# A transformer layer on one core: 56 columns of picks, value copies on ACT, the mix norm folded into the residual, chunk 5's shared expert moved

### Which function is being tuned?

```python
# x: 4 x 1024 tokens of 128
def attn(x):                                   # x = layernorm(dense)
    xg = nystrom_attention(x)                  # 8 heads of 64
    enc = xg[0] + x
    scores = (enc @ wq) @ (enc @ wk).T / sqrt(32)          # of batch 0
    contrib = adj_vals * scores[0][adj_rows, adj_cols]     # 16384 edges
    alpha = softmax(segment_sum(contrib, adj_rows))
    value = x @ wv_w + wv_b
    xl = alpha[:, None] * value
    sw = sigmoid(-xl) ** 2
    return xl * 2 * sw + 2 * enc * (1 - sw)
def ffn(x):                                    # 8 experts, 2 per token
    combine = top2_softmax(x @ gate_w.T)
    y = sum_e combine[e] * (gelu(x @ W1[e] + b1[e]) @ W2[e] + b2[e])
    return y + gelu(x @ sW1 + sb1) @ sW2 + sb2             # shared expert
x = x + layernorm(attn(layernorm(x)))          # the mix norm, first residual
out = x + layernorm(ffn(layernorm(x)))
```

### Which lines change?

1. KE, the columns that are picked on the chip, goes from 48 to 56: seven groups instead of six, and 72 gathers instead of 80.
2. The value's bias is added by a matmul of one row into PSUM, and ACT copies the value out (`value_copy`) at the head of a group; VectorE's `value_add` is gone.
3. ACT's `mix_norm` is gone. VectorE's `skip` multiplies by the reciprocal deviation and adds the residual in one instruction per tile. The shift is left out there and added in `root3` to the last norm's shift.
4. The first two `xsT_copy` stand ahead of `skip(1)`.
5. The shared expert and the result of chunk 5 move from the joint before part 2 and from beside the last tiles to behind the last tile.

```diff
-    KE = EC * 3 // 8
+    KE = EC * 7 // 16
...
-        JOINTS = {T1 - 1: (1, 2), T2 - 1: (3, 4, 5)}
+        JOINTS = {T1 - 1: (1, 2), T2 - 1: (3, 4)}
+        LATE = range(CHUNK0[NP] - 3, CHUNK0[NP])
...
-        for c, n in enumerate((T1 + 17, T2 + 16, T2 + 20, T3 + 10, T3 + 14, T3 + 18)):
+        for c, n in enumerate((T1 + 17, T2 + 16, T2 + 20, T3 + 10, T3 + 14)):
...
+            def value_copy(c):
+                act.wait_ge(s["value_in_psum"], c + 1)
+                act.copy(value[:, c * CW:(c + 1) * CW], PS[:, 7, :]).then_inc(s["value_ready"], 1)
...
             for g in range(NG):
+                for c in values_at(g):
+                    value_copy(c)
                 if g + 2 < NG:
...
-            def mix_norm(c):
...
                     shared_gelu(4)
                     shared_copy(3)
-                    shared_gelu(5)
                     shared_copy(4)
-                    mix_norm(6)
-                    mix_norm(7)
-                    shared_copy(5)
...
-            c = CHUNK0[NP] - 2
+            c = LATE[0]
             shared_gelu(c)
             shared_copy(c)
             shared_gelu(c + 1)
             last_norm(c)
             shared_copy(c + 1)
             out_store(c)
+            shared_gelu(c + 2)
             last_norm(c + 1)
+            shared_copy(c + 2)
             out_store(c + 1)
+            last_norm(c + 2)
+            out_store(c + 2)
...
             def skip(c):
-                dve.wait_ge(s["mix_normed"], c + 1)
-                ds.done(dve.tensor_tensor(x[:, chunk(c), :], yy[:, c % 2], x[:, chunk(c), :], ALU.add))
+                ds.wait()
+                for t in range(c * CH, (c + 1) * CH):
+                    i = dve.scalar_tensor_tensor(x[:, t, :], yy[:, c % 2, t % CH, :], root[:, 0, t:t + 1], x[:, t, :],
+                                                 ALU.mult, ALU.add)
+                ds.done(i)
                 moments(lambda t: x[:, c * CH + t, :], mvx, c)
...
-                dve.scalar_tensor_tensor(shiftf[:, chunk(c)], mvf[:, chunk(c), 0], -1.0, root[:, 2, chunk(c)], ALU.mult, ALU.mult)\
+                ds.done(dve.scalar_tensor_tensor(shiftf[:, chunk(c)], mvf[:, chunk(c), 0], -1.0, root[:, 2, chunk(c)], ALU.mult, ALU.mult))
+                dve.tensor_tensor(shiftf[:, chunk(c)], shiftf[:, chunk(c)], shiftm[:, chunk(c)], ALU.add)\
...
             root1(1)
-            skip(1)
             xsT_copy(0)
             xsT_copy(1)
+            skip(1)
...
             def value_step(c):
                 after(pe, s["value_ready"], c)
+                pe.matmul(PS[:, 7, :].rearrange("p (t d) -> p t d", t=CH), combT[CH * E:CH * E + 1, 0, :],
+                          spread(wvb_sb[CH * E:CH * E + 1, :].unsqueeze(1), 1, CH), start=True, stop=False)
...
                     shared_up(3)
                     shared_up(4)
                     shared_down(3)
-                    shared_up(5)
                     shared_down(4)
-                    shared_down(5)
...
-            for c in range(CHUNK0[NP] - 2, CHUNK0[NP]):
+            for c in LATE:
                 shared_up(c)
                 shared_down(c)
```

More of the change, by code:

```diff
@@ L307, in sandwich_kernel @@
             fills_made pads_stored
-            th_done sw_ready mix_stats mix_normed x2_ready x2T_in_psum x2T_copied logits_in_psum
+            th_done sw_ready mix_stats x2_ready x2T_in_psum x2T_copied logits_in_psum
             gap_ready share_ready assign_ready pos_in_psum index_ready owner_ready comb_ready misc_in_psum misc_copied
@@ L370, in sandwich_kernel @@
                    ("weigh", "mix", "spread1", "root1", "skip", "root2", "norm2", "turn", "logits", "rank", "locate", "misc",
-                    "shared", "gathered", "root3", "added", "gate", "normed", "last_normed", "stored")}
+                    "shared", "gathered", "root3", "added", "gate", "last_normed", "stored")}
         def step_at(name, *pairs):
@@ L393, in sandwich_kernel @@
         step_at("root1", (13, 2), (T1 + 6, 3), (T2 - 1, 4))
-        step_at("normed", (T1 + 7, 5))
         step_at("root2", (1, 1), (T1 - 1, 2), (T1 + 9, 3), (T2 + 3, 4))
@@ L796, in gate @@
                     act.wait_ge(s["alpha_ready"], 2)
+                    act.wait_ge(s["value_ready"], NT // CH)
                 if c >= 2:
@@ L886, in beside_tiles @@
                     x2T_copy(c)
-                for c in beside2["normed"][n]:
-                    mix_norm(c)
                 for c in beside2["last_normed"][n]:
@@ L904, in _ @@
             gate(1)
-            mix_norm(0)
             gate(2)
@@ L910, in _ @@
             misc_copy(0)
-            mix_norm(1)
-            mix_norm(2)
             shared_copy(0)
@@ L919, in _ @@
                     shared_gelu(1)
-                    mix_norm(3)
                     shared_gelu(2)
                     shared_copy(1)
-                    mix_norm(4)
                     shared_copy(2)
@@ L1132, in _ @@
             dve.wait_ge(s["bc_copied"], 2)
[L1133 to L1137, removed]
             def pick(g):
@@ L1176, in _ @@
                 row_onehots(g * EC // NG, (g + 1) * EC // NG)
-                for c in values_at(g):
-                    value_add(c)
                 dots(g)
@@ L1236, in weigh @@
             def weigh(c):
+                if c == 0:
+                    dve.wait_ge(s["value_ready"], NT // CH)
                 for t in range(CH):
@@ L1691, in value_step @@
                     m = pe.matmul(PS[:, 7, t * P:(t + 1) * P], xT[:, tile * P:(tile + 1) * P], wv_sb[:],
-                                  start=True, stop=True)
+                                  start=False, stop=(t == CH - 1))
                 m.then_inc(s["value_in_psum"], 1)
@@ L1711, in _ @@
             pe.wait_ge(s["qkp_ready"], TB // 2)
+            pe.wait_ge(s["fills_made"], 2)
             for g in range(NG):
@@ L1734, in _ @@
             m.then_inc(s["araw_in_psum"], 1)
-            pe.wait_ge(s["fills_made"], 2)
             pe.wait_ge(s["ffn_loaded"], 16 * (1 + 2 * CH + 2 + E))
```

### What does the profiler show before the change?

One profiled execution on the slowest core, in us unless ns is written; L12 is line 12 of the kernel. 1 busy time (PEld: TensorE's weight loads), 2 busy tenths in 40 slices (PEclk: granted clock), 3 DMA queues, 4 the chain that ended last, 5 costly groups with the idle time before them and its releaser, 6 DMA issues.

```text
span 608.5 us, 13017 instructions
## 1 busy us (share of the span) xinstructions
PE 476.4 (78%) x4432; PEld 399.7 (66%) x4432; DVE 338.6 (56%) x1358; ACT 245.1 (40%) x668; POOL 213.3 (35%) x235
## 2 busy tenths in 40 slices
PE   2589899894964976207798989788999899998970
PEld 2476667353864966204698679786589898997740
DVE  4884821405895693665856445656436373257434
ACT  1424432253110200142356546536555466556522
POOL 3000000006777777104106322057317640275171
PEclk9968999995886986556798989979999899998995
DMA  9590000051000000603355426525227587795121
GB/s 253 143 287 22 1 1 0 1 241 36 3 3 2 4 3 3 174 2 100 116 161 153 125 62 197 168 90 163 79 68 218 177 246 207 213 255 148 53 52 47
DMA packets 75777, 65.04 MB, mean 107 GB/s; under 512 B 10161, under 2 KB 60602, under 8 KB 75714
## 3 DMA queue, kind: packets, MB, share of 16 engines
q1 hardware_dynamic: 52290, 47.64, 26.7%
q0 software_dynamic: 6656, 8.44, 5.0%
q10 hardware_dynamic: 16768, 8.13, 4.5%
HBM read 41.63 MB, written 22.55 MB: 105 GB/s over the span
## 4 chain that ended last, share of the span: by engine, by line
PE 51%; DVE 30%; issue 6%; ACT 5%; POOL 3%; DMA 2%; SPq 1%; POOLq 0%; ACTq 0%; DVEq 0%
PE PS L1816 9%; PE PS L1827 8%; DVE oht L1142 4%; PE PS L1788 4%; POOL yg L633 3%; PE PS L1799 3%; DVE onehot L1162 3%; PE PS L1700 2%; PE PS L1653 2%; PE PS L1571 2%; PE PS L1523 2%; DVE sh L1350 2%; DVE st L1210 2%; PE PS L1703 2%; ACT fin L867 1%
## 5 line engine op out<-in xcount | busy, mean ns | idle before, releaser
L857 ACT ACTIVATE gT<-PS,biasT 128x128 f32<-128x128 f32 x368 | 103.9, 368 | 69.2 <-PE PS L1816 69.2
L605 POOL DMA_INDIRECT gathered<-scores,idx x80 | 81.2, 1014 | 115.7 <-DMA scores<-dstage 91.7
L1816 PE MATMUL PS<-xsT,w1t 128*128 128x128 f32 x736 | 105.4, 290 | 15.2 <-issue 7.8
L1816 PEld LDWEIGHTS PS<-xsT,w1t 128*128 128x128 f32 x736 | 95.9, 204 | 19.0 <-issue 18.8
L621 POOL DMA_INDIRECT sorted<-X,pos_i x64 | 64.9, 1015 | 105.4 <-DVE pos_i L1313 86.4
L1827 PE MATMUL PS<-w,gT 128*128 x736 | 99.8, 281 | 0.5 <-ACT gT L857 0.5
L633 POOL DMA_INDIRECT yg<-result,pos_i x64 | 61.2, 957 | 107.5 <-issue 57.4
L1827 PEld LDWEIGHTS PS<-w,gT 128*128 128x128 f32 x736 | 92.6, 198 | 0.8 <-issue 0.7
L1340 DVE COPY yt<-PS 128x256 f32<-128x256 f32 (+1 forms) x48 | 19.7, 411 | 69.8 <-PE PS L1827 67.7
L1700 PE MATMUL PS<-qkp,oht 128*128 128x32 bf16 x1152 | 37.1, 179 | 0.0
L1700 PEld LDWEIGHTS PS<-qkp,oht 128*128 128x128 bf16 x1152 | 34.4, 98 | 1.9
(11 more groups left out here) (276 smaller groups left out, 737.4 us busy)
## 6 DMA issues: line engine op xcount, KB each, us to landing
w1t<-in_L_ffn_W_dram SPq DMA_DIRECT2D x92, 256.0 KB, 3.3
xs<-sorted SPq DMA_DIRECT2D x44, 128.0 KB
result<-yt ACTq DMA_DIRECT2D x44, 128.0 KB, 2.3
scores<-dstage SPq DMA_DIRECT2D x8, 512.0 KB, 2.6
sorted<-zeros SPq DMA_DIRECT2D x2, 1472.0 KB, 12.8
x<-in_L_attn_dense_dram SPq DMA_DIRECT2D x4, 512.0 KB, 6.5
w<-in_L_ffn_W_dram SPq DMA_DIRECT2D x8, 256.0 KB
out_dram<-fin ACTq DMA_DIRECT2D x8, 256.0 KB, 3.0
```

The lines of the kernel that those rows point to most:

```text
L605: pool.indirect_dma_start(gathered[:, j:j + 1], None, table, bass.IndirectOffsetOnAxis(ap=idx[:, j:j + 1], axis=0))\
L857: i = act.activation(gT[:, n % 3, f, :], PS[:, up_bank("tile", n), f * P:(f + 1) * P], ACT.Gelu, bias=biasT[:, f, n:n + 1])
L1816: m = pe.matmul(PS[:, up_bank("tile", n), f * P:(f + 1) * P], w1t[:, n % WS, f * P:(f + 1) * P], xsT[:, g % 2, n - PAIRS[g][0], :], start= ...
```

### What were the times without the change?

| | |
|---|---|
| time, 3 runs | 612.22 us median (610.57 to 612.56) |
| profiled execution | 610.22 us, its span 608.5 us |
| busy PE / DVE / ACT / POOL | 476.4 / 338.6 / 245.1 / 213.3 us |
| mean granted TensorE clock | 0.879 |
| PE busy, clock at 230 to 245 us | 10.47 of 15 us, 0.70 |
| PE waiting for the value add (L1135) at 140 to 250 us | 21.6 us in 5 waits |
| last shared expert on PE | its last matmuls (L1801) run 588.18 to 589.30 us |

### What happened to the run time?

Run time went down by 3.1%.

The kernel after took 593.02 us, median of 4 runs (590.89 to 594.04); the kernel before, beside it, 612.39 us, median of 4. The ratio is 0.9685, 95% interval 0.9652 to 0.9718. The profiled execution took 592.82 us with a span of 591.1 us, so 17.4 us of the gain can be followed in the two traces. First, lines of the page of the kernel after: the busy times, the granted clock in 40 slices, and the shares of the chain that ended last.

What follows compares the result with a forecast made beforehand. The prediction took VectorE as the picks' long chain and, in the tail, the last gathers landing after TensorE was done. Its terms summed to -17.8 us, 2 given back: 612.2 to about 596.5 us, range 590 to 603.

Steps and rivals of the forecast that it cites:

- The joint, -8.7 us: Joint before part 2: loses chunk 5's shared expert, 3.88 us up and 4.82 us down, for -8.7 us.
- The tail, +1.4 us: Behind the last tile: chunk 5's matmuls add 8.5 us, the last shared copy comes near 598.4 us, +1.4 us.
- The picks, -3 us: Picks: seventh group added, value adds gone, TensorE's last group starts near 229, dots end near 242.5 instead of 245.91: -3 us.
- The norm at chunk 0, -1.2 us: Chunk 0: folding the norm into the residual removes 1.2 us, part of -4.5 us together with the first tile.
- The first tile, -3.3 us: First tile: no longer waits for ACT's norm, residual and moments; copy of 299.95 starts near 296.6 us.
- Norms between the gelus and beside a tile, -2 us: Both joints and beside a tile: ACT's norms between the gelus and beside a tile go, for -2 us.
- Chunk 5's result taken from between the last tiles, -1 us: Last tiles: chunk 5's result no longer interrupts them, for -1 us.
- +2 us given back to late transfers: Late stages: 2 us of the summed gain given back because they wait for transfers.

### Why the sum came out and several of its steps did not

The forecast was 596.5 us (590 to 603), the median 593.02 us. The main cause of the gain is that chunk 5's shared expert left the joint before part 2 (the end of part 1's tiles, where shared experts are run), in which TensorE alone sets the pace, for the tail, where TensorE has time: with that alone undone the kernel took 600.15 us, 8.0 us more than the 592.1 us of the changed kernel. The picks (the extra columns and ACT's value copies) and the mix norm took 6.1 and 5.7 us out of their own stages. At the end 3.9 us were missed with the picks undone; with the norm undone 1.5 us, which is within the spread of the runs. These three together are 13.4 of the 19.4 us between the medians; where the rest comes from was not isolated, and the new order of the first xsT copies was undone in no run. The stages below are cut at first matmuls: "up to part 3's routing" is the stretch from the first bias matmul behind part 2's routing to that of part 3.

- **The joint, -8.7 us: right.** The stage up to part 3's routing lost 8.2 us, and with chunk 5 put back it was 8.5 us longer again, TensorE's matmuls standing there without a wait between them.
- **The tail, +1.4 us: too small.** It grew by 2.3 us. The forecast set it by the last copy of a shared expert, which ended at 579.31 us, and had no term for VectorE. VectorE begins when the first of the three shared experts is copied, at 561.82 us, after a wait of 8.71 us. It finishes a chunk, with a pass through ACT for its norm, before it takes the next, 8.8 us a chunk, and so takes the third at 579.49 us. TensorE's tail and this chain come out within 0.2 us of each other.
- **The picks, -3 us: mis-sized by half, and the wait only partly seen.** They gave 6.1 us. The forecast held VectorE's one-hots to be the long chain and let TensorE's last group, said to begin at 233.38 us before, wait for them until near 229 us. But what began at 233.38 us was the second value chunk of that group; its first began at 227.34 us. After the change TensorE reached the group at 224.03 us; from 153 us to the end of the picks it waited 0.68 us in all, and VectorE 8.20 us for the last group's products: TensorE had become the pace. What was overlooked is the group with two value chunks: the second one's matmuls wait for the first one's add out of PSUM, which stood behind VectorE's row one-hots. Before, this stopped TensorE for 10.43 us and then VectorE for 8.99 us in the third of six groups. Spreading the value chunks alone, with VectorE's adds and 48 columns kept, brought the last dots 9.7 us forward; seven groups, or ACT's copies, take that stall away as well. The forecast also left GpSimd off the path. That holds for the changed kernel with its 72 gathers; with 48 columns and ACT's copies VectorE waited 10.99 us for the last of 80. So the copies and the columns need each other in this stage: either one alone left 2.0 to 3.0 us of the picks' 6.1 behind. At the end of the kernel neither loss is clear: 593.01 and 592.31 us beside 592.1.
- **The norm at chunk 0, -1.2 us: right** (1.4). **The first tile, -3.3 us: it came, and at least half of it was given back.** From chunk 0's shared expert the first tile started 3.7 us sooner than before. Of this nothing was left at part 1's routing in the first trace of the changed kernel (45.20 us for the stretch, before 44.91), and 1.6 us in the second (43.30). Rows of TensorE's timeline, of the first trace and of the second:

```profile
298.36 0.66 PE L1736 MATMUL PS<-ident,X 128*128 128x128 f32 x4 [2.86 <-DVE X L1261]
```

```profile
299.31 0.66 PE L1736 MATMUL PS<-ident,X 128*128 128x128 f32 x4 [0.66 <-DVE X L1261]
```

  TensorE ran out of work and waited for VectorE's second norm, which comes behind two residuals: these residuals of chunks 1 and 2, not the copies of the first tiles, set the pace there. Behind the wait of 2.86 us its granted clock was 0.72 for 6 us, behind that of 0.66 us it was 1.00.
- **Norms between the gelus and beside a tile, -2 us: too small.** From part 1's to part 2's routing 4.3 us went, and all of them came back when the norm was put back on ACT. Besides ACT's 1.64 us per norm there is what follows: with the norm on ACT TensorE waits 1.86 us for its first tiles behind the first joint and then runs 16 matmuls in 3.52 us, at a lower clock; in the changed kernel it waits 0.41 us and takes 2.02 us.
- **Chunk 5's result taken from between the last tiles, -1 us, and +2 us given back to late transfers: neither shows in the sum.** The stage from part 3's routing to the last tile took 96.23 us before and 96.26 after. TensorE's idle time in it did fall by 1 us, from 6.1 to 5.1, but its 755 matmuls kept it busy 91.1 instead of 90.1 us. The forecast had no term for the clock. In four variants of the changed kernel (48 columns; 48 columns and VectorE's adds; these with the value chunks spread; the norm on ACT) the granted clock stayed at 1.00 in this stage, the same matmuls took 86.4 to 86.8 us and the stage 91.1 to 92.5 us. No wait for transfers of the size of the 2 us was added: VectorE waited 2.7 us for gathered results there before and 2.4 us after.

The terms that were too small (picks by 3, norms by 2) outweigh the first tile's, which was lost in the first trace (3), and the tail (1): the range held, on the fast side of the forecast. That the sum came so near is luck in part, since errors of 3 us and more in either direction cancelled. In the two profiled executions the difference is 17.4 us, that of the medians is 19.4 us; the steps above account for the first.

### What carries over to other kernels?

Work that only one engine can do belongs where that engine waits for another: the same 8.5 us of matmuls cost 8.5 us in a joint and 2 us in the tail. When two engines hand a buffer back and forth, look for the stage in which the hand-off happens twice: a copy that stands behind unrelated work in its engine's order stalls both engines there, and moving it or dealing the work out evenly can be worth more than the copy's own time (9.7 us at the last dots here, for copies of 0.68 us). And follow a lead stage by stage, from a common start: a gain that shows at one milestone may be gone at the next, and look at the granted clock beside each stage before a difference of a few microseconds is put down to the change.

### What did the runs show of the hardware?

TensorE's granted clock fell to a mixture of its two levels (1.2 and 2.4 GHz), 0.61 to 0.71 in slices of the profile, behind part 3's routing in both traces of the kernel after. It fell behind that routing in five of the nine traces, the kernel before among them, and stayed at 1.00 in four, though TensorE had waited 1.69 to 1.87 us there in all nine. Rows of TensorE's timeline, first of the kernel after, then of the same kernel with 48 columns picked on the chip instead of 56:

```profile
456.51 1.51 PE L1768 MATMUL PS<-owner_hot,b1rows 8*128 8x23 f32 x8 [1.82 <-DVE owner_hot L1308]
...
458.35 1.92 PE L1808 MATMUL PS<-xsT,w1t 128*128 128x128 f32 x8
```

```profile
460.35 1.04 PE L1768 MATMUL PS<-owner_hot,b1rows 8*128 8x23 f32 x8 [1.87 <-DVE owner_hot L1308]
...
461.55 1.06 PE L1808 MATMUL PS<-xsT,w1t 128*128 128x128 f32 x8
```

A wait of 1.82 us was followed by eight matmuls of 1.92 us, one of 1.87 us by the same eight in 1.06 us. So the length of this wait did not by itself decide the clock, and a lead of some microseconds can be lost or won by it: the 755 matmuls between 456 and 553 us took 91.1 us with the falls of the clock and 86.6 us without, in these two kernels. The Trainium skill (TensorE: Matmul & The Clock Gate, Part 1) says that the warm-up at a kernel's start is run-variable, the same kernel showing another number of slow matmuls from run to run. In the two traces of the kernel after the clock differed at the first tiles (0.72 and 1.00 in the 6 us behind TensorE's wait there), and agreed behind part 3's routing, where the kernels that differed were different kernels.
